# A ring of gathered chunks filled by two engines: GpSimd keeps 14 places, SyncE fills two more row by row

### Which function is being tuned?

```python
x = x + _L0_gnn_ref(_layernorm(x), src, dst, ...)      # sums of gathered rows, batch norm, relu
x = x + _L0_ffn_ref(_layernorm(x)[None], ...)[0]        # 8 experts, top 1
x = x + _L1_gnn_ref(_layernorm(x), [src, dst], edge_weight, ...)
x = x + _L1_ffn_ref(_layernorm(x)[None], ...)[0]        # 8 experts, top 2

# _L1_gnn_ref: row = src, col = dst, self-loops added
deg = segment_sum(ew_sl, row_sl); dinv = rsqrt(deg)
norm = dinv[row_sl] * ew_sl * dinv[col_sl]
xw = h6_all @ W
h7 = segment_sum(xw[col_sl] * norm[:, None], row_sl) + b
out = relu(h7 @ W1 + b1) @ W2 + b2
```

### Which lines change?

Twelve of the 782 chunks, every 56th (56, 112, ... 672), are no longer gathered by GpSimd. SyncE reads their row numbers into registers, eight at a time, and issues one DMA of 1 KB for each row, into two ring places of their own that take turns. GpSimd's ring has the other 14 places, for the 770 chunks that are left. The parts of a fetched chunk are put into SyncE's program at steps of three items, from 64 items ahead of the chunk's own, among the stores and loads of the pairs, whose order in SyncE's program is now given by item numbers, two items after the step that makes the data. VectorE computes the ring place of each item by some more small steps and keeps the row numbers in a list; both are done under the mixture of experts that comes before the layer. The two semaphores of the edge loads count the fetched chunks.

```diff
-RING2 = 16
+RING2 = 14
+RING2_ROWS = 16
...
+ROWS_A_LOAD = 8
+PARTS_A_CHUNK = P // ROWS_A_LOAD
+
+
+def fetch_time(at, part):
+    return max(0, at - 64 + 3 * part)
+
+
+FETCH_EVERY, FETCHES = 56, 12
+FETCHED2 = [FETCH_EVERY * (n + 1) for n in range(FETCHES)]
+POOLED2 = [c for c in range(CH) if c not in FETCHED2]
...
-    dst_loaded, next_loaded, src_loaded, w_loaded = [sem(f"edge_{k}_loaded") for k in ("dst", "next", "src", "weight")]
+    dst_loaded, next_loaded, src_loaded, w_loaded = [sem(f"edge_{k}_loaded") for k in ("dst", "next", "src_then_chunk_rows0", "weight_then_chunk_rows1")]
+    fetched2_in = [src_loaded, w_loaded]
...
-    ring2_in = ring_in + [rows_stored] + late_in
+    ring2_in = ring_in + [rows_stored, late_in[0]]
...
-        vs.then(v.tensor_scalar(slot2, ci2, RING2 - 1, None, ALU.bitwise_and))
-        vs.then(v.tensor_copy(ring2, slot2))
+        vs.then(v.tensor_scalar(slot2, chunk2, 1171.0, -1171.0, ALU.mult, ALU.add))
+        vs.then(v.tensor_scalar(slot2, slot2, 16, None, ALU.arith_shift_right))
+        vs.then(v.tensor_copy(before2, slot2))
+        vs.then(v.tensor_scalar(before2, before2, 0.0, float(FETCHES), ALU.max, ALU.min))
+        vs.then(v.tensor_copy(slot2, before2))
+        vs.then(v.tensor_scalar(slot2, slot2, 1, None, ALU.bitwise_and))
+        vs.then(v.tensor_copy(other2, slot2))
+        vs.then(v.tensor_scalar(own2, before2, float(FETCH_EVERY), float(FETCH_EVERY), ALU.mult, ALU.add))
+        vs.then(v.tensor_tensor(own2, own2, chunk2, ALU.is_equal))
+        vs.then(v.scalar_tensor_tensor(own2, before2, float(FETCHES), own2, ALU.is_lt, ALU.mult))
+        vs.then(v.tensor_tensor(ring2, chunk2, before2, ALU.subtract))
+        vs.then(v.tensor_scalar(slot2, ring2, 2341.0, None, ALU.mult))
+        vs.then(v.tensor_scalar(slot2, slot2, 15, None, ALU.arith_shift_right))
+        vs.then(v.tensor_copy(before2, slot2))
+        vs.then(v.scalar_tensor_tensor(ring2, before2, -float(RING2), ring2, ALU.mult, ALU.add))
+        vs.then(v.scalar_tensor_tensor(other2, other2, float(RING2), ring2, ALU.add, ALU.subtract))
+        vs.then(v.tensor_tensor(other2, other2, own2, ALU.mult))
+        vs.then(v.tensor_tensor(ring2, ring2, other2, ALU.add))
         v.tensor_scalar(ring2, ring2, float(D), None, ALU.mult).then_inc(cf_ready, 1)
...
+        vs.then(v.tensor_copy(fetch_list2.rearrange("p (j e) -> p j e", e=P), runs2[:, :, :, 0]))
+        v.tensor_scalar(fetch_list2, fetch_list2, 7, 1, ALU.arith_shift_right, ALU.logical_shift_left).then_inc(late_known, 1)
...
     def ring2_loaded(c):
-        return ring2_in[c % RING2], 16 * (ring_loads(1, c % RING2) + c // RING2 + 1)
+        if c in FETCHED2:
+            n = FETCHED2.index(c)
+            return fetched2_in[n % 2], EDGES + 16 * P * (n // 2 + 1)
+        q = POOLED2.index(c)
+        return ring2_in[q % RING2], 16 * (ring_loads(1, q % RING2) + q // RING2 + 1)
...
+    def fetch_chunk_sync(n, part):
+        c = FETCHED2[n]
+        if n >= 2 and part == 0:
+            y.wait_ge(sum_made, ITEMS + LAST_OF_CHUNK[FETCHED2[n - 2]] + 1)
+        lane = part * ROWS_A_LOAD
+        at, row = c // P * P + lane, (RING2 + n % 2) * D
+        rows = reg_values(ENG.SP, fetch_list2[c % P:c % P + 1, at:at + ROWS_A_LOAD], 2 * T * P - 2)
+        for e in range(ROWS_A_LOAD):
+            y.dma_start(ring_flat[lane + e:lane + e + 1, row:row + D], tab[1][ds(rows[e], 1), :]).then_inc(fetched2_in[n % 2], 16)
 
...
-                if i < CH:
-                    m.wait_ge(*ring2_loaded(i))
+                if i < len(POOLED2):
+                    m.wait_ge(*ring2_loaded(POOLED2[i]))
                 else:
                     m.wait_ge(runs_in, late_item_loaded(i))
                 row = ring_flat[:, i % RING2 * D:(i % RING2 + 1) * D]
...
+            for q, c in enumerate(POOLED2):
+                if q >= RING2 and (q - RING2) % 4 == 0:
+                    g.wait_ge(sum_made, ITEMS + LAST_OF_CHUNK[POOLED2[min(len(POOLED2), q + 4) - 1 - RING2]] + 1)
+                g.indirect_dma_start(ring_flat[:, q % RING2 * D:(q % RING2 + 1) * D], None, tab[1],
+                                     IndirectOffsetOnAxis(ap=gidx_c[:, c:c + 1], axis=0)).then_inc(ring2_in[q % RING2], 16)
...
-        for gi in range(HEADS):
-            a, n = pairs[gi]
+        if when is not when_late:
+            y.wait_ge(late_known, 3)
+        load_ahead(0)
+        for i in range(head_ends(when) + STORE_LAG):
+            for gi in due(when, 6, i - STORE_LAG):
+                store_rows(gi)
+            for gi in due(when, 12, i - STORE_LAG):
+                store_normed(gi)
+                load_ahead(gi + 1)
+            if when is not when_late:
+                for n, c in enumerate(FETCHED2):
+                    for part in range(PARTS_A_CHUNK):
+                        if fetch_time(17 * c // 16, part) == i:
+                            fetch_chunk_sync(n, part)
+
+    STORE_LAG = 2
+
+    def load_ahead(gi):
+        if gi < HEADS:
             load_pair(gi + 2)
             for k in range(2 * E1):
                 if sums_under(k) == gi and gi:
                     load_part(k)
-            y.wait_ge(x_out, gi + 1)
-            if a + n < T:
-                y.dma_start(out[a * P:(a + n) * P, :].rearrange("(t p) d -> p t d", p=P),
-                            X[:, a:a + n, :]).then_inc(x_stored, 16)
-            else:
-                y.dma_start(out[(T - 1) * P:N, :], X[0:LAST, T - 1, :]).then_inc(x_stored, 16)
-            y.wait_ge(gates_made, 3 * gi + 3)
-            y.wait_ge(applied2, gi + 1)
-            y.dma_start(tab2[a * P:(a + n) * P, :].rearrange("(t p) d -> p t d", p=P),
-                        norm2[:, gi % 3, 0:n, :]).then_inc(hid_stored[gi % 3], 16)
+
+    def store_rows(gi):
+        a, n = pairs[gi]
+        y.wait_ge(x_out, gi + 1)
+        if a + n < T:
+            y.dma_start(out[a * P:(a + n) * P, :].rearrange("(t p) d -> p t d", p=P),
+                        X[:, a:a + n, :]).then_inc(x_stored, 16)
+        else:
+            y.dma_start(out[(T - 1) * P:N, :], X[0:LAST, T - 1, :]).then_inc(x_stored, 16)
+
+    def store_normed(gi):
+        a, n = pairs[gi]
+        y.wait_ge(gates_made, 3 * gi + 3)
+        y.wait_ge(applied2, gi + 1)
+        y.dma_start(tab2[a * P:(a + n) * P, :].rearrange("(t p) d -> p t d", p=P),
+                    norm2[:, gi % 3, 0:n, :]).then_inc(hid_stored[gi % 3], 16)
```

More of the change, by code:

```diff
@@ L209, in build @@
     ring = view(R, 0, RING * AW).rearrange("p (n a) -> p n a", a=AW)
-    ring_flat = view(R, 0, RING2 * D)
+    ring_flat = view(R, 0, RING2_ROWS * D)
     after_ring = 4 * RING * AW
@@ L326, in build @@
     i_int2, i_end2 = space(42496, T, I32), space(42752, T)
-    ti2, cf2, chunk2, ring2, begin2, end2 = [space(43008 + 28 * n, IJ) for n in range(6)]
-    ci2, slot2 = [space(43008 + 28 * n, IJ, I32) for n in range(6, 8)]
+    ti2, cf2, chunk2, ring2, begin2, end2, before2, own2, other2 = [space(43008 + 28 * n, IJ) for n in range(9)]
+    ci2, slot2 = [space(43008 + 28 * n, IJ, I32) for n in range(9, 11)]
     x_flat = X[:, :, :].rearrange("p t d -> p (t d)")
     item_runs = view(x_flat, 30720, IJ * P * 2).rearrange("p (j e r) -> p j e r", j=IJ, r=2)
+    fetch_list2 = view(x_flat, 46592, IJ * P, I32)
     in_tile = view(x_flat, 37888, IJ * P).rearrange("p (j e) -> p j e", e=P)
@@ L388, in ring_loads @@
         return ((len(range(k, ITEMS, RING)) + len(range(k % NG, SLOTS0, NG)) if l else 0)
-                + (len(range(k, CH, RING2)) if l == 2 else 0))
+                + (len(range(k, len(POOLED2), RING2)) if l == 2 else 0))
     middle_in = sem("middle_rows_loaded")
@@ L922, in ring2_loaded @@
     def ring2_loaded(c):
-        return ring2_in[c % RING2], 16 * (ring_loads(1, c % RING2) + c // RING2 + 1)
-    def late_item_loaded(i):
-        return 16 * (2 * IJ + i - CH + 1)
+        if c in FETCHED2:
[3 more added lines that the diff above has]
+        return ring2_in[q % RING2], 16 * (ring_loads(1, q % RING2) + q // RING2 + 1)
+    def late_item_loaded(i):
+        return 16 * (2 * IJ + i - len(POOLED2) + 1)
+    def fetch_chunk_sync(n, part):
[7 more added lines that the diff above has]
+            y.dma_start(ring_flat[lane + e:lane + e + 1, row:row + D], tab[1][ds(rows[e], 1), :]).then_inc(fetched2_in[n % 2], 16)
     def second_aggregate_tensor(when, beside):
@@ L933, in read_ring_offsets @@
             i = k * 8
-            regs[k] = reg_values(ENG.PE, roff[i // P:i // P + 1, i % P:i % P + min(8, ITEMS - i)], (RING2 - 1) * D)
+            regs[k] = reg_values(ENG.PE, roff[i // P:i // P + 1, i % P:i % P + min(8, ITEMS - i)], (RING2_ROWS - 1) * D)
         if when is not when_late:
@@ L962, in second_aggregate_gpsimd @@
             for i in range(ITEMS):
-                if i >= CH:
+                if i >= len(POOLED2):
                     g.wait_ge(sum_made, ITEMS + i)
@@ L968, in second_aggregate_gpsimd @@
                                      IndirectOffsetOnAxis(ap=gidx[:, i:i + 1], axis=0)
```

(4 more changed lines are left out.)

### What did one profiled run look like?

How to read it: one execution, slowest core, us unless ns; L and a number is a source line. 1 busy time by engine, 2 the same in 40 slices (tenths; PEclk the granted TensorE clock), 3 DMA queues, 4 the chain that set the end, 5 groups by cost and what they waited for, 6 DMA issues and landing times.

```text
span 3717.1 us, 51012 instructions
## 1 busy us (share of the span) xinstructions
PE 2846.2 (77%) x13585; PEld 2145.7 (58%) x13585; DVE 2381.7 (64%) x6208; ACT 1319.4 (35%) x3355; POOL 2127.8 (57%) x2137
## 2 busy tenths in 40 slices
PE   7667776877878778996898566676667667689999
PEld 5344444666666654555677344454444444479998
DVE  6676786877878777655566455565556556654443
ACT  6334555666666554441111001111111111134554
POOL 2666666666666644402555666666666666346666
PEclk9888788999998989998899687778788787799999
DMA  6333333333333335533454443334334344323443
GB/s 195 90 91 89 87 91 89 93 91 92 93 90 93 94 87 164 155 144 115 155 167 148 124 118 114 115 113 121 108 112 121 116 119 119 91 48 61 68 67 60
DMA packets 207902, 400.42 MB, mean 108 GB/s; under 512 B 47637, under 2 KB 131182, under 8 KB 207360
## 3 DMA queue, kind: packets, MB, share of 16 engines
q0 software_dynamic: 122656, 297.70, 30.2%
q1 hardware_dynamic: 83136, 97.49, 8.0%
q10 hardware_dynamic: 1824, 1.84, 0.2%
HBM read 311.61 MB, written 88.96 MB: 108 GB/s over the span
## 4 chain that ended last, share of the span: by engine, by line
PE 51%; another core or an unknown queue 17%; DVE 15%; issue 13%; ACT 2%; DVEq 1%; POOL 0%; DMA 0%; ACTq 0%; POOLq 0%
PE bank L908 9%; PE bank L951 6%; PE bank L2486 5%; PE bank L2495 5%; PE bank L2069 5%; DVE acc_or_weights L870 5%; PE bank L1769 5%; PE bank L1532 4%; PE bank L1222 3%; PE bank L1305 3%; PE bank L2235 2%; PE bank L2266 1%; DVE normed L1705 1%; PE bank L1875 1%
## 5 line engine op out<-in xcount | busy, mean ns | idle before, releaser
L870 DVE TENSOR_TENSOR acc_or_weights<-bank,acc_or_weights 128x257 f32 (+1 forms) x1660 | 699.7, 422 | 727.8 <-remote 388.7
L919 POOL DMA_INDIRECT ring_or_weights<-gather_table,item_other_node x830 | 793.2, 956 | 451.4 <-issue 217.8
L974 POOL DMA_INDIRECT ring_or_weights<-scaled_and_whole_rows,edge_records_by_src x782 | 742.9, 950 | 414.7 <-issue 216.2
L908 PE MATMUL bank<-ring_or_weights,normed 128*128 128x257 f32 x1660 | 567.4, 443 | 307.8 <-DVE acc_or_weights L870 185.2
L951 PE MATMUL bank<-ring_or_weights,normed 128*128 x1660 | 555.8, 471 | 266.7 <-issue 123.5
L951 PEld LDWEIGHTS bank<-ring_or_weights,normed 128*128 128x128 f32 x1660 | 347.3, 229 | 437.1 <-issue 394.6
L908 PEld LDWEIGHTS bank<-ring_or_weights,normed 128*128 128x128 f32 x1660 | 305.6, 213 | 467.7 <-issue 426.5
L858 DVE TENSOR_SCALAR normed<-iota_row,item_local_node,item_weight 128x128 f32<-128x128 f32 x830 | 288.4, 349 | 6.6 <-issue 6.6
L1286 ACT ACTIVATE acc_or_weights<-iota_row,ring_or_weights 128x128 f32<-128x128 f32 x782 | 284.9, 391 | 7.2 <-ACT acc_or_weights L1293 0.2
L2528 POOL DMA_INDIRECT out_rows<-normed x112 | 177.9, 1588 | 123.4 <-DVE normed L2403 90.3
L2069 PE MATMUL bank<-acc_or_weights,normed 128*128 x896 | 222.2, 403 | 27.1 <-issue 13.7
(11 more groups left out here) (398 smaller groups left out, 4570.4 us busy)
## 6 DMA issues: line engine op xcount, KB each, us to landing
hidden_rows<-normed SPq DMA_DIRECT2D x49, 512.0 KB
ring_or_weights<-gather_table,item_other_node POOLq DMA_INDIRECT x830
ring_or_weights<-scaled_and_whole_rows,edge_records_by_src POOLq DMA_INDIRECT x782
acc_or_weights<-in_L_ffn_Wd SPq DMA_DIRECT2D x8, 1024.0 KB
acc_or_weights<-in_L_ffn_W SPq DMA_DIRECT2D x16, 512.0 KB
hidden_rows<-x_rows SPq DMA_DIRECT2D x7, 896.0 KB
gather_table<-normed SPq DMA_DIRECT2D x24, 258.0 KB
normed<-scaled_and_whole_rows SPq DMA_DIRECT2D x24, 256.0 KB
```

Source lines behind the costliest of these rows:

```text
L870: v.tensor_tensor(into, sum_bank(l, i)[:, 0:width], into, ALU.add).then_inc(added, 1)
L908: m.matmul(sum_bank(0, i)[:, 0:AW], lhsT=hot1[:, i % (2 * HOTS), :], rhs=ring[:, i % RING, 0:AW], start=True, stop=True).then_inc(sum_made, 1)
L919: g.indirect_dma_start(ring[:, i % RING, 0:D], None, table, IndirectOffsetOnAxis(ap=gidx[:, i:i + 1], axis=0)).then_inc(ring_in[i % RING], 16)
L974: g.indirect_dma_start(ring_flat[:, c % RING2 * D:(c % RING2 + 1) * D], None, tab[1], IndirectOffsetOnAxis(ap=gidx_c[:, c:c + 1], axis=0)) ...
```

### How long did it take before?

| what | value |
|---|---|
| time, median of 3 runs | 3729.35 us (3727.7 to 3732.99) |
| the profiled execution | 3718.87 us, its span 3717.1 us |
| PE (TensorE) busy over the span | 2846.2 us, 77% |
| DVE (VectorE) busy | 2381.7 us, 64% |
| POOL (GpSimd) busy | 2127.8 us, 57% |
| second layer's gathers (line 974) | 782, 950 ns each, 742.9 us busy |
| their idle time before | 414.7 us |
| second layer's sums (line 951) | 1660 passes, 555.8 us busy, 266.7 us idle before |

### What happened to the run time?

The edit cost 11.0% of the run time.

| | before | after |
|---|---|---|
| time, median of 8 runs each | 3728.75 us | 4138.61 us (4132.55 to 4147.65) |
| ratio to before, with 95% interval | 1 | 1.1103 [1.1088, 1.1118] |
| the profiled execution, its span | 3717.1 us | 4148.5 us |
| first to last gather of the second layer | 2047.0 to 3200.7 us, 1153.7 us | 2053.5 to 3632.4 us, 1578.9 us |

The spans differ by 431.4 us. Of these, 425.2 us lie between the first and the last gather of the second layer, 6.5 us ahead of it, and what follows the last gather is as long as before (516.1 against 516.4 us).

A forecast was written before the change was run, and what follows sets the result against it. No engine was taken as full; a latency loop through GpSimd's ring set the second layer's pace. Lost places outweighed fewer gathers, 1159 against 1153.7 us, 5 us more: 3729 + 5 = 3734 us, range 3710 to 3775.

The forecast's parts named there:

- no change to slightly slower: Whole kernel: sum 3729 + 5 us; within 0.2% chance 0.30, slower by over 0.2% chance 0.40.
- if one costs what its store costs, 0.36 us, a chunk takes 46 us: SyncE, second layer: 1,536 one-row transfers at the store's price, 46 us a chunk plus register loads, so in time.
- a margin of 83 us: SyncE, second layer: time between fetched chunks, 56 chunks x 1.475 us, said to hold each chunk's transfers and register loads.
- The way to slower that was named: SyncE rows cost twice 0.36 us, each of 12 late chunks stalls TensorE some 5 us: about 3790 us; slower 0.40.
- GpSimd's waits as a loop of latency: Second layer's gather: twelve gathers, then a 2.4 to 2.9 us pause, 17.42 us a loop; the ring's size counts.
- the two lost places: GpSimd's ring, second layer: two fewer places put ten gathers at 14.8 us, 1.48 us a chunk, 2% above now.
- Twelve fewer gathers: GpSimd, second layer: 12 gathers off it save 17.7 us at 1.475 us each, or 14.7 us at 1.22 us.
- The line that was drawn through the first layer's loop: Through 8 gathers in 12.16 us and 12 in 17.42 us; gave 1.505 us a chunk, 1159 us against 1153.7.
- VectorE's extra steps: VectorE, the stage before the second layer's gather: extra small steps, perhaps 1 us.
- the single rows' traffic: SyncE's one-row transfers in the second layer: a few microseconds for their traffic.

### Why was the prediction wrong?

Forecast were 3734 us, from 3710 to 3775, with "no change to slightly slower" as the likeliest outcome. The kernel takes 4138.61 us.

**The main cause.** SyncE can't issue the rows in time. Every fetched chunk is 128 one-row transfers at addresses held in registers, and beside running gathers one takes about 1.4 us (21 in 29.31 us), so a chunk would take some 180 us and has 83. TensorE takes the items in order, so it stands until the last row has landed; VectorE and GpSimd stand with it. GpSimd's twelve waits of 31 to 45 us sum to 429 us in the trace, where the spans differ by 431, and each of TensorE's twelve long idle stretches ends 1.3 to 1.7 us after the start of a fetched chunk's last row. With the same number of bytes into the same places as one transfer at a fixed address in place of each eight the kernel took 3724.44 us against 3722.47 (ratio 1.0005), and with one row in eight by register, the other seven in one transfer, and all register loads kept, 3716.1 against 3718.15. With all 1,536 one-row transfers, but at fixed addresses, it took 3735.5 us in its one run. With six chunks, each started some 135 us ahead of its item and taking SyncE 154 to 178 us, it lost 85 us; with three, started 240 us ahead, it lost 13.

**The step that failed: "if one costs what its store costs, 0.36 us, a chunk takes 46 us".** That store is one instruction with a fixed address, issued right after a wait; in the trace before it takes 0.35 to 0.36 us each of its 25 times, beside gathers too. The fetched row is a register computation, a move and a transfer in a long row of the same: 0.52 us even while the core stands still, about 1.4 us beside gathers. At fixed addresses a row took 0.57 us beside gathers. The term was mis-sized by a factor of over three: 154 to 180 us and not 46. The kernel before has no register-addressed transfer on SyncE, so its rows could not price one; a price that can't be read calls for a wider range, all the more where a margin of 83 us turns into a stall of the whole core.

**The way to slower that was named was the right one, and too small.** It doubled the row's cost and put a stall at 5 us, 3790 us in all. By its own row of 0.72 us a chunk would have been 92 us against 83, 9 us too long and not 5. The row cost four times as much and the stalls were 36 us on average, since a slow SyncE doesn't start afresh with each chunk: what is late stays late, and only the stall itself, in which rows are fast, lets it catch up. An estimate from the two measured prices gives the same: in 83 us beside gathers SyncE issues 83 / 1.40 = 59 rows, and the other 69 take 69 x 0.52 = 36 us of stall.

**Reading GpSimd's waits as a loop of latency was wrong.** The prediction took the pause of 2.4 to 2.9 us after twelve gathers for the end of a long way from issue to landing, which the ring has to hide, and put the two lost places at 2% of that loop's rate, 5 us in all with the gain of fewer gathers. With a ring of 14 places and nothing fetched by SyncE the time was unchanged (3721.85 against 3722.47 us, ratio 0.9999). The records of the DMA packets in the trace before tell how long a gather takes (from the start of its issue to the end of the last of the 16 packets of 4 bytes that close each gather):

```
us from the start of a gather's issue to the end of its last 4-byte packet, 782 gathers, kernel before
5%: 2.36   25%: 2.40   median: 2.44   75%: 2.59   95%: 4.80
```

When one of GpSimd's 78 pauses of over 1 us begins, mostly two gathers are still under way (63 times), and when it ends mostly none (56 times): the ring's other places hold chunks that have landed and aren't summed. The ring is full because the items are the slow side, not because the gathers are. The Trainium skill, "DMA: Bandwidth & Descriptors", section "Anatomy of one DMA — SWDGE (gpsimd) path", fits a DMA that GpSimd issues as 2.0 us plus its bytes over 436 GB/s. By that an estimate for the 131,072 bytes of a gather is 2.3 us, and the trace's median of 2.44 us agrees within 0.2 us.

**Twelve fewer gathers are worth nothing.** The prediction put 14.7 to 17.7 us on them. In the run with eight rows to a transfer, where nothing was late and GpSimd had 12 gathers less, the ratio was 1.0005 [0.9983, 1.0026], and the kernel with 14 places and all 782 gathers was no slower (3724.44 and 3721.85 us). This follows from the same misreading: an engine that waits 198.5 us for its consumer isn't what bounds the layer. The line that was drawn through the first layer's loop (eight gathers in 12.16 us with 12 places) and the second's (twelve in 17.42 us with 16) priced a ring of 14, and the measured price is nothing; whether the first layer's gathers follow their consumer too was not tried.

**Other small terms.** VectorE's extra steps, put at 1 us, may be more: the second layer's gathers begin at 2053.5 us and not at 2047.0, and at 2052.3 to 2060.3 us in the six variants. No run isolates it, and with 14 places alone, extra steps included, the whole kernel is as fast as before. These steps and the single rows' traffic were named and not added into the forecast. The traffic may cost something: with three chunks and time enough 13 us remain outside of stalls. With 384 transfers in place of 1,536 nothing remains (3716.1 us against 3718.15).

**What stays open.** Why an instruction of SyncE is slow beside gathers. The records of the traces narrow it down. This table has the mean time from the start of one instruction of a fetched row to the start of SyncE's next, while the core runs (GpSimd's pauses of under 10 us included), by the number of gathers that are issued and haven't landed (29 to 145 instructions in each place of the last column, over 130 in the others):

```
gathers on their way               0      1      2   3 and more
register computation (after)    0.06   0.25   0.44   0.53 us
move (after)                    0.08   0.24   0.50   0.47 us
transfer (after)                0.24   0.42   0.54   0.56 us
transfer (fixed addresses)      0.27   0.47   0.62   1.00 us
```

So any instruction of such a long row is slowed, register or not, and a row by register has three of them. It goes with the gathers on their way and not with the other engines' work: with none on its way, in the short pauses, TensorE is busy 74% of the time and SyncE is fast. Not each instruction is slow: 23 to 27% of them take over 0.6 us beside gathers, most of these 0.7 us, and most of the others are about as fast as in the stalls. And in the kernel before SyncE's stores, issued one by one after a wait, keep their 0.36 us with one to three gathers on their way. This is read from the traces and no run varies it: neither the supply of SyncE's instructions nor a path shared with the gathers was tried. Nor was it tried what bounds the items themselves.

### What carries over to other kernels?

Before a helper engine takes over work, price its instruction in the form that it will have (register address, one row, beside the same traffic), multiply by the count, and compare with the time between two deadlines. Compare the time for one deadline with the lead of its first instruction too: with six chunks the distance sufficed and the start was too late, 85 us. If in-order consumers wait for it, being late costs the whole core. If the engine to be relieved already waits for free places, first look whether those places hold data that has landed: then it isn't the bound, and neither its work nor the ring's size is worth anything. The Trainium skill, "DMA: Bandwidth & Descriptors", section "Rules for kernel authors", advises to join many small transfers into one large; the run with eight rows to a transfer points the same way, 3724.44 us against 4138.61, but most of that isn't the joining: with all 1,536 transfers kept and only the registers gone it was 3735.5 us.

### What did the runs show of the hardware?

- A one-row transfer (1 KB) of SyncE at a register's address: 0.52 us with the other engines at a stand (77 in 39.67 us), about 1.4 us beside GpSimd's gathers (21 in 29.31 us; 1.6 us in another run, 72 in 115.31 us), register loads included. At a fixed address beside gathers: 0.57 us (160 in 90.60 us).
- A register computation of SyncE in such a row of transfers: 0.06 us to the next instruction with no gather on its way, 0.25 us with one, 0.44 us with two, the other engines running in each case.
- A gather of 128 rows of 1 KB by GpSimd lands 2.44 us (median) after the start of its issue, of which the issue is 0.95 us.
- Eight registers are loaded from SBUF by one instruction of SyncE, 0.72 us in the median, 1.5 us at most beside gathers.
